# Cross-attention of a Perceiver layer: a pipeline three batches deep, maxima over two banks, second scores in single banks

**Trace summary.** The page is one execution under the profiler, slowest core; times in us unless marked ns, Lnnn a source line. Parts: engine busy times, 40 slices in busy tenths (PEclk is TensorE's granted clock), DMA queues, the critical chain, the costliest instruction groups (busy, mean ns, idle before and its releaser), DMA issues.

```text
span 1608.3 us, 28565 instructions
## 1 busy us (share of the span) xinstructions
PE 1397.6 (87%) x11346; PEld 634.4 (39%) x11346; DVE 1057.7 (66%) x2150; ACT 719.2 (45%) x1047; POOL 226.9 (14%) x169
## 2 busy tenths in 40 slices
PE   4589999999999999936849999997888999999778
PEld 2223333333333333322324454543334545555333
DVE  6897777666667766268779496867644868434642
ACT  2524444554444544365534455552346544453220
POOL 5266555544420000000000000000000000000000
PEclk9679999999899999968978898887899989998879
DMA  6178666565632200001101121111122111111101
GB/s 221 72 272 298 240 215 210 186 220 210 226 143 82 108 0 1 1 26 51 55 26 53 54 80 53 53 53 53 53 79 75 58 53 54 70 63 54 54 35 46
DMA packets 40508, 159.11 MB, mean 99 GB/s; under 512 B 5152, under 2 KB 5536, under 8 KB 38368
## 3 DMA queue, kind: packets, MB, share of 16 engines
q1 hardware_dynamic: 40416, 157.83, 27.2%
HBM read 130.54 MB, written 27.26 MB: 98 GB/s over the span
## 4 chain that ended last, share of the span: by engine, by line
PE 76%; DVE 12%; ACT 7%; issue 3%; POOL 1%; DMA 0%; SPq 0%; DVEq 0%; ACTq 0%; POOLq 0%
PE ps L672 22%; PE ps L533 12%; PE ps L490 7%; PE ps L466 6%; PE ps L518 6%; PE ps L709 4%; PE ps L681 4%; PE ps L595 3%; PE ps L802 3%; PE ps L449 2%; PE ps L866 1%; PE ps L578 1%; DVE wst L1316 1%; DVE arena L1195 1%; DVE arena L1294 1%
## 5 line engine op out<-in xcount | busy, mean ns | idle before, releaser
L933 ACT ACTIVATE arena<-ps 128x1024 f32<-128x1024 f32 (+1 forms) x208 | 211.5, 1024 | 250.7 <-PE ps L518 250.0
L1190 DVE TENSOR_REDUCE arena<-ps 128x1 f32<-128x400 f32 (+1 forms) x512 | 259.2, 567 | 37.8 <-PE ps L490 36.9
L672 PE MATMUL ps<-arena,wh 128*128 128x512 f16 x1024 | 262.2, 415 | 10.6 <-ACT arena L1004 10.6
L672 PEld LDWEIGHTS ps<-arena,wh 128*128 128x128 f16 x1024 | 107.2, 106 | 169.0 <-issue 66.9
L533 PE MATMUL ps<-arena 128*32 128x256 f32 (+1 forms) x1664 | 136.3, 399 | 26.0 <-ACT arena L933 24.8
L490 PE MATMUL ps<-arena 96*128 96x400 f16 (+1 forms) x512 | 147.5, 357 | 0.0
L518 PE MATMUL ps<-arena 104*128 (+2 forms) x416 | 124.5, 387 | 8.7 <-DVE arena L1195 8.7
L533 PE MATMUL ps<-arena,ones 128*32 128x256 f32 (+1 forms) x1664 | 130.0, 383 | 0.0
L1289 DVE TENSOR_TENSOR arena<-arena 128x128 f32<-128x128 f32 x256 | 74.7, 292 | 84.0 <-ACT arena L976 75.6
L672 PE MATMUL ps<-arena,wl 128*128 128x512 f16 x512 | 121.0, 379 | 0.0
L409 POOL TENSOR_TENSOR wl<-wst,wh 128x1024 f16<-128x1024 f32 x52 | 111.7, 2149 | 4.3
(11 more groups left out here) (209 smaller groups left out, 1948.2 us busy)
## 6 DMA issues: line engine op xcount, KB each, us to landing
arena<-in_ctx SPq DMA_DIRECT2D x16, 3202.0 KB, 11.4
wst<-in_w SPq DMA_DIRECT2D x52, 512.0 KB, 7.1
wh<-w SPq DMA_DIRECT2D x46, 512.0 KB, 3.2
wl<-w SPq DMA_DIRECT2D x46, 512.0 KB, 4.1
w<-wh SPq DMA_DIRECT2D x48, 256.0 KB, 4.4
w<-wl SPq DMA_DIRECT2D x48, 256.0 KB, 5.0
x<-in_x SPq DMA_DIRECT2D x8, 256.0 KB, 4.4
out_x<-x SPq DMA_DIRECT2D x8, 256.0 KB, 2.0
```

Of the source, the lines that this page charges most:

```text
L672: last = mm(bank(j), a[:, c, j % 2, :], b[:, c, :], start=(k == 0), stop=(k == 3 * VC - 1))
L933: f(pr[s][0:nk, :].rearrange("p (q n) -> p q n", q=2), ps[0:nk, 2 * s:2 * s + 2, :], ACT.Exp, scale=SC).then_inc(s_exp, 1)
L1190: V.tensor_reduce(mxp[:, i, k:k + 1], ps[:, 5 + p % 3, 0:w], AX.X, ALU.max).then_inc(s_itemfree, 1)
```

**Timings so far.**

| what | value |
|---|---|
| median time of 3 runs | 1593.52 us (1593.43 to 1595.21) |
| the profiled execution | 1610.35 us, span 1608.3 us |
| TensorE busy over the span | 1397.6 us (87%) |
| VectorE / ScalarE busy over the span | 1057.7 us (66%) / 719.2 us (45%) |
| from 300 to 400 us: TensorE / VectorE / ScalarE busy | 93.50 / 65.90 / 49.40 us, granted clock 0.97 |
| from 400 to 500 us: the same | 95.16 / 69.32 / 45.89 us, granted clock 0.95 |
| first and last reciprocal of the attention | 138.2 and 662.0 us |

**Task.**

```python
q = layernorm(x)                                  # (16, 64, 512)
qh = (q @ w_q).reshape(16, 64, 16, 32)            # 16 heads x 64 rows = 1024 queries of a batch
kvp = ctx @ w_kv                                  # (16, 1601, 64)
k, v = kvp[..., :32], kvp[..., 32:]
p = softmax(einsum('bihd,bjd->bhij', qh, k) / sqrt(32))
x = x + concat_heads(einsum('bhij,bjd->bhid', p, v)) @ w_concat
...                                               # recurrence and feed-forward part, untouched
```

**Modification.** The pipeline over batches gets one stage more: during batch b, keys and values are made for b + 2 (at steps 0 and 4, turned at 8), first scores and maxima for b + 1. Keys and values have three buffers in place of two. First scores go in units of two banks, each with one maximum over both (16 for a batch in place of 32; neighbouring blocks share a column), through two pairs of banks. Second scores go through two single banks, with one exponential for each. The third copy of the keys' high part is made by a DMA from ScalarE's queue in place of VectorE. Loops over pairs of batches are written out. The first products that make the scores stay as they were. In the diff, cut to its core, the lines taken away are left out of the longer functions.

```diff
-ITEMS = 36
-V_STEP = 2
+UNITS = 16
+ITEMS = UNITS + 1
+COPIES = 1
+PVB = 2
+UNITS_AT = (2, 2, 1, 2, 1, 2, 1, 2, 1, 2, 0, 0, 0)
+KV_AT, V_AT, TURN_AT = (0, 4), 8, 10
...
-        ks = [carve(802, F16) for _ in range(2)]
+        ks = [carve(802, F16) for _ in range(3)]
         vt = carve(1602)
-        vv = [carve(KT * DH).rearrange("p (k n) -> p k n", k=KT) for _ in range(2)]
+        vv = [carve(KT * DH).rearrange("p (k n) -> p k n", k=KT) for _ in range(3)]
...
-                sp.wait_ge(s_item, ITEMS * (b - 2) + 2)
+                sp.wait_ge(s_kvp, 2 * (b - 1))
...
+            def kv(b, p):
                 if p == 0:
+                    pe.wait_ge(s_ctx[b % 2], 16 * (b // 2 + 1))
+                    wait(pe, s_vv, b)
+                else:
+                    pe.wait_ge(s_klo, 2 * b + 1)
                 for c in range(DC):
                     for r in range(2):
                         k0, n = BLK[2 * p + r]
+                        last = mm(ps[64 * r:64 * r + 64, 3, 0:n], wkv[:, c, :], ctx[b % 2][:, c, k0:k0 + n],
                                   start=(c == 0), stop=(c == DC - 1))
+                last.then_inc(s_kvp, 1)
             def v_turn(b):
+                pe.wait_ge(s_klo, 2 * b + 2)
                 for kt in range(KT):
                     nk = min(P, NKEY - kt * P)
+                    last = nc.tensor.transpose(ps[0:nk, 3, 32 * kt:32 * kt + 32], vt[96:128, kt * P:kt * P + nk],
                                                ident[96:128, 96:128])
+                last.then_inc(s_vt, 1)
+            def item_bank(b, n):
+                wait(pe, s_itemfree, ITEMS * b + n - 1)
+                return 4 + 2 * ((ITEMS * b + n) % 2)
+            def s1(b, n):
+                o = item_bank(b, n)
+                i, part = divmod(n, 2)
+                if n == 0:
+                    pe.wait_ge(s_copied, 16 * COPIES * (b + 1))
+                    pe.wait_ge(s_klo, 2 * b + 2)
+                for e in range(2):
+                    k0 = (KB - 1) * (2 * part + e)
+                    last = mm(ps[:, o + e, 0:KB], qs[0:96, b * 1024 + i * P:b * 1024 + (i + 1) * P], ks[b % 3][0:96, k0:k0 + KB],
+                              start=True, stop=True)
                 last.then_inc(s_item, 1)
             def turn_max(b):
+                o = item_bank(b, UNITS)
+                pe.wait_ge(s_mx, b + 1)
+                nc.tensor.transpose(ps[0:8, o, 0:P], mx, ident[:, :]).then_inc(s_item, 1)
+            def s2(b, kt, q):
+                n = 2 * (KT * b + kt) + q
+                nk = min(P, NKEY - kt * P)
+                wait(pe, s_exp, n - 1)
+                if kt == 0 and q == 0:
+                    pe.wait_ge(s_itemfree, ITEMS * (b + 1))
+                mm(ps[0:nk, n % 2, :], ks[b % 3][0:104, kt * P:kt * P + nk],
+                   qs[0:104, b * 1024 + q * 512:b * 1024 + q * 512 + 512], start=True, stop=True).then_inc(s_s2, 1)
+            def pv(b, kt):
                 k = KT * b + kt
                 nk = min(P, NKEY - kt * P)
+                pe.wait_ge(s_exp, 2 * k + 2)
                 if kt == 0:
+                    pe.wait_ge(s_vv, b + 1)
                     wait(pe, s_pvfree, b)
+                for h, a in enumerate((vv[b % 3][0:nk, kt, :], ones[0:nk, 0:DH])):
                     for j in range(4):
+                        last = mm(ps[32 * j:32 * j + 32, PVB, 256 * h:256 * h + 256].rearrange("p (c t) -> p c t", c=DC), a,
+                                  pr[k % 2][0:nk, :].rearrange("p (c j t) -> p c j t", c=DC, j=4)[:, :, j, :],
+                                  start=(kt == 0 and h == 0), stop=(kt == KT - 1 and h == 1))
                 last.then_inc(s_pv, 1)
+            pe.wait_ge(s_wkv, 16)
+            pe.wait_ge(s_qlo, 8)
+            kv(0, 0)
+            kv(0, 1)
+            v_turn(0)
+            for n in range(UNITS):
+                if n == 8:
+                    kv(1, 0)
+                if n == 12:
+                    kv(1, 1)
+                s1(0, n)
+            turn_max(0)
+            v_turn(1)
+            for q in range(2):
+                s2(0, 0, q)
+            for b in range(B):
+                n = 0
                 for kt in range(KT):
+                    nb, nkt = (b, kt + 1) if kt + 1 < KT else (b + 1, 0)
+                    if nb < B:
+                        s2(nb, nkt, 0)
+                    if b + 1 < B and n < n_at(kt):
+                        s1(b + 1, n)
+                        n += 1
+                    if nb < B:
+                        s2(nb, nkt, 1)
+                    if b + 2 < B and kt in KV_AT:
+                        kv(b + 2, KV_AT.index(kt))
+                    if b + 2 < B and kt == V_AT:
+                        v_turn(b + 2)
+                    pv(b, kt)
+                    if b + 1 < B and n < n_at(kt):
+                        s1(b + 1, n)
+                        n += 1
+                    if b + 1 < B and kt == TURN_AT:
+                        turn_max(b + 1)
...
+            def kv(b, p, r):
+                if p == 0 and r == 0:
+                    wait(act, s_s2, 2 * KT * (b - 2))
+                    wait(act, s_vt, b)
+                if r == 0:
+                    act.wait_ge(s_kvp, 2 * b + p + 1)
+                k0, w = BLK[2 * p + r]
+                f(ks[b % 3][0:32, k0:k0 + w], ps[64 * r:64 * r + 32, 3, 0:w], ACT.Copy, scale=XS)
+                f(vt[96:128, k0:k0 + w], ps[64 * r + 32:64 * r + 64, 3, 0:w], ACT.Copy).then_inc(s_khi, 1)
+            def copies(b):
+                act.wait_ge(s_khi, 4 * b + 4)
+                nc.scalar.dma_start(ks[b % 3][64:96, 0:NKEY], ks[b % 3][0:32, 0:NKEY]).then_inc(s_copied, 16)
+            def probs(b, kt):
                 k = KT * b + kt
                 nk = min(P, NKEY - kt * P)
                 wait(act, s_pv, k - 1)
+                for q in range(2):
+                    n = 2 * k + q
+                    act.wait_ge(s_s2, n + 1)
+                    f(pr[k % 2][0:nk, 512 * q:512 * q + 512], ps[0:nk, n % 2, :], ACT.Exp, scale=SC).then_inc(s_exp, 1)
+            def attn_hi(b):
+                act.wait_ge(s_pvfree, b + 1)
+                f(oth[:, :, b * T:(b + 1) * T], on[b % 2], ACT.Copy, scale=XS).then_inc(s_oh, 1)
+            for p in range(2):
+                for r in range(2):
+                    kv(0, p, r)
+            act.wait_ge(s_cdve, 1)
+            copies(0)
+            for p in range(2):
+                for r in range(2):
+                    kv(1, p, r)
+            copies(1)
+            for b in range(B):
                 for kt in range(KT):
+                    probs(b, kt)
+                    if b + 2 < B:
+                        for p in range(2):
+                            if kt in (KV_AT[p] + 1, KV_AT[p] + 2):
+                                kv(b + 2, p, kt - KV_AT[p] - 1)
+                        if kt == KV_AT[1] + 3:
+                            copies(b + 2)
+                    if kt == 3 and b:
+                        attn_hi(b - 1)
+            attn_hi(B - 1)
...
+            def k_lo(b, p):
+                for r in range(2):
+                    k0, w = BLK[2 * p + r]
+                    dve.wait_ge(s_khi, 4 * b + 2 * p + r + 1)
+                    last = V.scalar_tensor_tensor(ks[b % 3][32:64, k0:k0 + w], ps[64 * r:64 * r + 32, 3, 0:w], XS,
+                                                  ks[b % 3][0:32, k0:k0 + w], ALU.mult, ALU.subtract)
+                last.then_inc(s_klo, 1)
+            def v_copy(b):
+                dve.wait_ge(s_vt, b + 1)
+                wait(dve, s_pv, KT * (b - 2))
+                vp = ps[:, 3, 0:KT * 32].rearrange("p (k n) -> p k n", k=KT)
+                V.tensor_copy(vv[b % 3][:, 0:KT - 1, :], vp[:, 0:KT - 1, :])
                 nk = NKEY - (KT - 1) * P
+                V.tensor_copy(vv[b % 3][0:nk, KT - 1, :], vp[0:nk, KT - 1, :]).then_inc(s_vv, 1)
+            def unit_max(b, n):
+                dve.wait_ge(s_item, ITEMS * b + n + 1)
+                o = 4 + 2 * ((ITEMS * b + n) % 2)
+                V.tensor_reduce(mxp[:, n // 2, n % 2:n % 2 + 1], ps[:, o:o + 2, 0:KB], AX.XY, ALU.max).then_inc(s_itemfree, 1)
+            def row_max(b):
+                dve.wait_ge(s_itemfree, ITEMS * b + UNITS)
                 V.tensor_reduce(mx, mxp, AX.X, ALU.max, negate=True).then_inc(s_mx, 1)
+            def shift(b):
+                dve.wait_ge(s_item, ITEMS * (b + 1))
+                o = 4 + 2 * ((ITEMS * b + UNITS) % 2)
+                V.tensor_tensor(qs[96:104, b * 1024:(b + 1) * 1024].rearrange("p (i n) -> p i n", i=8),
+                                ps[0:8, o, 0:P].unsqueeze(1).to_broadcast([8, 8, P]), eye8[:, :, :],
                                 ALU.mult).then_inc(s_itemfree, 1)
+            def finish(b):
                 dve.wait_ge(s_pv, KT * (b + 1))
+                o = ps[:, PVB, :].rearrange("p (k c t) -> p k c t", k=2, c=DC)
                 V.reciprocal(rl, o[:, 1]).then_inc(s_rl, 1)
                 dve.wait_ge(s_rl, b + 1)
```

(156 more changed lines are left out.)

**After the run.** The kernel now needs 2.2% more time.

| | before | after |
|---|---|---|
| median time | 1593.99 us (1593.43 to 1595.21, 4 runs) | 1627.39 us (1625.46 to 1640.07, 4 runs) |
| first reciprocal of the attention | 138.18 us | 170.10 us |
| from it, 13 batches take | 467.11 us | 474.35 us |
| the batch after these / the last one | 34.99 / 21.76 us | 27.30 / 21.52 us |
| last reciprocal | 662.04 us | 693.27 us |

VectorE's reciprocal closes a batch, so from one to the next is the time of a batch. The kernel became slower, by a ratio of 1.0225 (95% interval 1.0173 to 1.0278), 33.4 us by the medians. The profiled execution of the kernel before was itself 16 us longer than its median, with three batches of 38.10, 39.66 and 38.11 us at a lower clock: all thirteen have the wait of 1.64 us of the earlier trace rows, and after it the clock fell in these three.

What follows compares the result with a forecast made beforehand. TensorE was taken as the limit, paced by short hand-offs. Before, 15 x 36.1 + 18 = 559.5 us; after, 14 x 33.4 + 23.5 + 19 + 9, 519: about 38 us gained, 1555 us predicted, range 1525 to 1587.

Steps and rivals of the forecast that it cites:

- the time of a step on TensorE: Full batch after: six two-unit steps at 2.0, four one-unit at 1.65, three without units at 1.3 us, in all 22.5.
- TensorE is paced by short hand-offs: Steady step before: products restart every 2.30 us; VectorE's four maxima take 2.02 us and wait 0.28 us for a product.
- Two new waits of about 1.65 us each: Second key product and transposes stand behind both low parts and a maximum just issued; 3.3 us per batch in all.
- The clock falls after each new wait, 4 us a batch, as the strongest way to the other side: Both new waits lower the clock, 4 us more per batch, about 1612 us; slower was given 0.10.
- the 36.1 us that the sum took for a batch before: Full batch of the kernel before: fifteen intervals between reciprocals last 523.8 us, with about 18 for the last batch.
- 9 us more in the opening: Opening of the changed kernel: second keys made early and the copy's landing add 9 us.
- Keys made two batches ahead take a wait away: Near a batch's head, sums wait 1.64 us for an exponential behind key evictions; the change puts keys two batches ahead.
- small terms: Rest of a full batch's sum: two key products at 2.91, 5.8 us; transposes 1.3; small gaps 0.5.
- the last two batches: End of the attention after the change: 23.5 us for the batch without keys, 19 for the last.
- the 40.5 us that the sum would have gained: All batches: 559.5 us before, 519 after; the prediction gave the gain as about 38 us.

Runs made afterwards that it cites:

- all three repairs: Changed kernel with both keys' low parts ahead of their step's maxima, table set-up in last batch, first batch's second key product in a free bank: 1563.18 us, ratio 0.9820.

**Why the prediction was wrong.**

It forecast 1555 us, 38 less; the kernel took 1627.39, 33.4 more. Two terms of its sum failed: the time of a step on TensorE, put at 2.0, 1.65 and 1.3 us where 2.24, 1.87 and 1.55 were measured, and the opening, put at 9 us where it cost 32.

The main cause of the measured outcome is the place of the keys' low parts in VectorE's program. They stand behind a maximum of the same step, and TensorE's second key product and its turn of the values each wait 1.49 us for them in every full batch (one in which all stages of the pipeline run); after the second wait the granted clock fell in nine batches of thirteen (to 0.50 from 417 to 420 us, for one), at 1.58 us each. With nothing but these low parts put ahead of that step's maxima the kernel took 1574.16 us: 53 us less, 0.9819 of the kernel before, every full batch 32.68 us in place of 36.49 on average. The forecast had these two waits in its sum, at 3.3 us a batch, and counted on a gain in spite of them; it was the gain that it had too large. VectorE takes its instructions in the order of the program, so a short instruction that TensorE needs at once pays for the long one ahead of it. (The Trainium skill, "PSUM — Partial Sum Buffer", section "Engine vs sequencer instructions", states that VectorE's queue is strictly first in, first out; the trace agrees: the low parts start at 401.32 us, behind the maximum of 0.99 us from 400.30.)

The second cause is the opening. The first reciprocal, the end of the first batch, came 31.9 us later, and only 7.7 came back in the batch that no longer makes keys. With the set-up of later tables moved out of it alone the kernel took 1621.55 us, with the second key product in a free bank as well 1617.66 us, both slower than the kernel before; with both and the low parts first it took 1563.18 us, and its first reciprocal still came 13.5 us later than in the kernel before.

Point by point:

- *TensorE is paced by short hand-offs.* This step failed, and it cost most. The 0.28 us that VectorE waited for a product in each steady step were read as a hand-off that holds both engines back; they show that VectorE was done earlier than TensorE. With each maximum cut to half its columns, the step of the kernel before went from 2.30 to 2.24 us only. So TensorE's own work takes about 2.24 us of the step, and the changed kernel's step with two units (two double first scores, two second scores, one set of sums) takes just that. The prediction had put 2.0 us for it, 1.65 for a step with one unit and 1.3 for one with none; they measured 2.24, 1.87 and 1.55. Six, four and three of them make 25.6 us instead of 22.5, 3.1 us for each batch, 40 us over thirteen. Those shorter steps were estimates with no row behind them; the steady step that the trace showed, 2.30 us, was the better one.
- *Two new waits of about 1.65 us each.* Right in place and cause, near in size: 1.49 us each. But they were only listed as a term; their price with the clock, 36.49 - 32.68 = 3.8 us a batch, was all of what the deeper pipeline gains and more: without them a batch takes 32.68 us against 35.12 undisturbed before, a gain of 2.44; with them it loses 1.4.
- *The clock falls after each new wait, 4 us a batch, as the strongest way to the other side.* It came in part: after the second wait only, in nine batches of thirteen, 1.1 us on average. The row that it was read from, 1.03 in place of 0.64 us at 433.64, was an exception: the same wait of 1.64 us stands in all thirteen batches of the kernel before, and the clock fell after it in three. These three also raise the 36.1 us that the sum took for a batch before; the other ten took 35.12. With the second low part alone put first, one wait of 1.49 us was left, all full batches took 34.20 us and none had a lower clock; the time was 1599.24 us.
- *9 us more in the opening.* This step failed too, by its size: it measured 32. The prediction counted the keys made earlier and the copy's landing. It left out that the opening runs at a lowered clock (the first key product takes 5.60 us there, 2.91 later), that both key products share one bank (the second waited 2.74 us for the low parts of the first), and that VectorE's set-up lies ahead of the maxima of batch 1, which the new order needs at once: TensorE waited 9.79 us.
- *Keys made two batches ahead take a wait away.* That gain is real: the wait of 1.64 us for an exponential behind the key evictions is gone from the steady batches, and so is the one of 0.5 us at the turned maxima; both lie in the 2.44 us. That nearly all of that gain comes from these two waits (2.2 us) was not tried by itself. Nor were the maxima over two banks; they can have brought little, since in the kernel before even maxima over half of the columns made a batch only 0.45 us shorter.

In sum: 3.1 us for each of thirteen batches in the steps and 1.1 from the clock, less 0.3 on the waits and 0.8 on small terms, make the full batch 36.49 instead of 33.4 us, 40 us; the last two batches, 27.3 and 21.5 us instead of 23.5 and 19, add 6; the opening, 32 us instead of 9 less the 2.7 that batch 0 was to gain, adds 26. That is 72 us, the way from the 40.5 us that the sum would have gained (559.5 - 519; the forecast made about 38 of it without saying why) to the 31.2 that these stages of the trace lost.

**What to carry to other kernels.**

An engine that waits a little in each step for another need not be pacing that step: cut its work in half, and see whether the step follows, before work is taken off it. When an instruction is moved to serve a later stage, look at what stands ahead of it on its own engine: it should go ahead of long work whose result isn't needed yet. And a deeper pipeline has to be costed at its opening from the rows there, clock and neighbouring set-up included, not from steady rows.

**What the runs showed of the hardware.**

*A small VectorE instruction was held up by GpSimd.* The timeline of the changed kernel in the opening, GpSimd's splitting of weights and VectorE's product of two single columns:

```profile
127.44 2.43 POOL L419 TENSOR_TENSOR wl<-wst,wh 128x1024 f16<-128x1024 f32 x1
...
132.58 2.12 POOL L419 TENSOR_TENSOR wl<-wst,wh 128x1024 f16<-128x1024 f32 x1
...
132.73 1.98 DVE L1251 TENSOR_TENSOR nit<-nit 128x1 f32<-128x1 f32 x1
```

The same product with the set-up in the last batch, where GpSimd is idle:

```profile
670.41 0.16 DVE L1252 TENSOR_TENSOR nit<-nit 128x1 f32<-128x1 f32 x1
```

In the opening it ended at 134.71 us, with GpSimd's instruction (132.58 + 2.12 = 134.70). The whole set-up block took 16.9 us in the opening and 7.0 in the last batch; in the kernel before, where GpSimd worked for part of it, 10.1. The Trainium skill, "SBUF — State Buffer", section "Who interferes with whom", says that a VectorE instruction with two inputs in SBUF contends with a GpSimd instruction that reads SBUF, and calls the ports that they share an exclusive lock; the trace agrees for this product. The same section says that on this chip a reduction never contends, and the maxima indeed took 0.98 to 1.00 us each from 150 to 690 us, whether GpSimd was busy or idle.

*The clock fell behind waits of 1.5 us in some batches and not in others.* With the first wait of 1.49 us alone in a batch, 13 of 13 batches ran at full clock. With the second one 12.6 us behind it, the clock fell after the second in 9 of 13. In the kernel before, with one wait of 1.64 us and one of 0.52 in each batch, it fell after the longer in 3 of 13. Why the others were spared, and whether the second wait would do it alone, stays open.

*A small copy that was issued earlier was not used earlier by as much.* The copy of the keys goes out on ScalarE's queue while a context is being loaded. In four openings it was issued at 88.49 (the changed kernel), 86.17 (set-up moved), 83.24 (second key product in a free bank as well) and 82.53 us (all three repairs), and used at 90.76, 91.56, 89.38 and 88.76: 2.3, 5.4, 6.1 and 6.2 us later. In all four the DMA engines were busy throughout from 84 to 88 us (mean share 0.95 to 1.06) and much less in the last us before the use (0.04 to 0.44). That the copy waited behind the load is read from this, and was not tried.
